# Autocorrelation with ScalarE swaps and exponentials in PSUM, and new instruction orders at the ends of three stages

**Profiler page.** The page is one execution under the profiler, slowest core; times in us unless marked ns, Lnnn a source line. Parts: engine busy times, 40 slices in busy tenths (PEclk is TensorE's granted clock), DMA queues, the critical chain, the costliest instruction groups (busy, mean ns, idle before and its releaser), DMA issues.

```text
span 919.6 us, 22457 instructions
## 1 busy us (share of the span) xinstructions
PE 855.2 (93%) x9192; PEld 692.4 (75%) x9192; DVE 597.6 (65%) x1526; ACT 419.6 (46%) x1078; POOL 265.4 (29%) x316
## 2 busy tenths in 40 slices
PE   6999998897997989899999798999999999999995
PEld 5777776674554777677777687888999898989983
DVE  3555665467896576567776543997377747665776
ACT  4354434344554334255555353543555364526532
POOL 1122222275985641101233246760000100010001
PEclk9999999999999999899999899999999999999998
DMA  6400000132231110000000011230000010000001
GB/s 225 159 20 15 20 16 23 60 93 81 80 100 36 46 40 4 9 27 17 17 17 17 26 36 57 88 122 8 24 1 2 1 47 1 2 2 24 2 2 46
DMA packets 21237, 37.11 MB, mean 40 GB/s; under 512 B 3264, under 2 KB 7488, under 8 KB 20880
## 3 DMA queue, kind: packets, MB, share of 16 engines
q1 hardware_dynamic: 21088, 35.62, 12.7%
q10 hardware_dynamic: 48, 0.07, 0.0%
HBM read 29.16 MB, written 2.10 MB: 34 GB/s over the span
## 4 chain that ended last, share of the span: by engine, by line
PE 73%; DVE 16%; issue 4%; POOL 2%; ACT 2%; DMA 2%; SPq 1%; POOLq 0%; DVEq 0%; ACTq 0%
PE bank L749 17%; PE bank L751 15%; PE bank L750 15%; PE bank L870 6%; PE bank L1142 4%; PE bank L891 3%; DVE tank L2348 3%; PE bank L844 2%; DVE tank L2358 2%; PE bank L875 2%; DVE tank L2263 1%; DVE tank L2134 1%; PE bank L829 1%; PE bank L1005 1%; PE bank L768 1%
## 5 line engine op out<-in xcount | busy, mean ns | idle before, releaser
L749 PE MATMUL bank<-wr,hTl 128*128 128x512 f32 (+3 forms) x472 | 190.6, 404 | 4.7 <-DVE wr L2063 2.3
L751 PE MATMUL bank<-wr,hTh 128*128 128x512 f32 (+3 forms) x472 | 181.5, 384 | 0.0
L750 PE MATMUL bank<-wr,hTh 128*128 128x512 f32 (+3 forms) x472 | 181.2, 384 | 0.0
L2134 DVE TENSOR_REDUCE tank<-bank 128x4 f32<-128x512 f32 x128 | 82.4, 686 | 57.0 <-PE bank L844 57.0
L749 PEld LDWEIGHTS bank<-wr,hTl 128*128 128x128 f32 (+1 forms) x472 | 90.3, 191 | 28.6 <-issue 8.6
L1406 ACT ACTIVATE pT<-bank 128x512 f32<-128x512 f32 x128 | 70.0, 605 | 88.1 <-PE bank L844 88.1
L751 PEld LDWEIGHTS bank<-wr,hTh 128*128 128x128 f32 (+1 forms) x472 | 90.0, 191 | 17.5
L750 PEld LDWEIGHTS bank<-wr,hTh 128*128 128x128 f32 (+1 forms) x472 | 90.4, 192 | 15.5 <-issue 1.2
L870 PE MATMUL bank<-qk 32*128 32x128 f32 x1024 | 75.5, 286 | 19.3 <-DVE tank L2134 8.8
L870 PEld LDWEIGHTS bank<-qk 32*128 32x128 f32 x1024 | 63.4, 188 | 35.9 <-issue 25.0
L875 PE MATMUL bank<-qk 32*128 32x128 f32 x1024 | 75.1, 285 | 0.3 <-DMA qk<-tank 0.3
(11 more groups left out here) (238 smaller groups left out, 1854.3 us busy)
## 6 DMA issues: line engine op xcount, KB each, us to landing
raw<-w_qkv_dram SPq DMA_DIRECT2D x12, 256.0 KB, 2.9
raw<-w_xq_dram SPq DMA_DIRECT2D x16, 192.0 KB, 2.4
raw<-w_xo_dram SPq DMA_DIRECT2D x12, 256.0 KB, 2.8
x_all<-x_dram SPq DMA_DIRECT2D x8, 256.0 KB, 6.4
cin<-ctx_dram SPq DMA_DIRECT2D x8, 256.0 KB, 2.9
cin<-ctxT_dram SPq DMA_DIRECT2D x8, 256.0 KB, 2.9
out_dram<-x_all SPq DMA_DIRECT2D x8, 256.0 KB, 2.0
qk<-extra_dram SPq DMA_DIRECT2D x124, 16.0 KB
```

The lines of the kernel that those rows point to most:

```text
L749: mm(dst, lhs[1], rhs[0], start=start, stop=False)
L750: mm(dst, lhs[0], rhs[1], start=False, stop=False)
L751: return mm(dst, lhs[0], rhs[0], start=False, stop=stop)
L2134: v.tensor_reduce(nm[b % 2][:, at:at + KT], s_bank[n][:, :].rearrange("p (m t) -> p m t", m=KT), AX, ALU.max, negate=True).then_inc(max_re ...
```

**Old kernel.**

| | before |
|---|---|
| median of 3 runs | 920.09 us (919.88 to 921.89) |
| profiled execution / its span | 921.42 us / 919.6 us |
| busy PE, DVE, ACT, POOL | 93%, 65%, 46%, 29% of the span |
| chain that ended last | PE 73%, DVE 16%, issue 4%, POOL 2%, ACT 2%, DMA 2% |
| granted clock of PE, mean | 0.98 |

**Computes.**

```python
def _autocorrelation(Q, K, V):              # per batch and head, L = 128
    corr = ifft(fft(q) * conj(fft(k))).real
    w, idx = top_k(corr, int(2 * log(L)))    # 9 lags of each feature
    w = softmax(w)
    for i in range(topk):
        out += w[i] * v[minimum(idx[i] + pos, L - 1)]
```

**Patch.**

- The even half of each swapped context spectrum (`spec[b][1]`) is written by two ACT instructions of 64 partitions from PSUM, scaled by a column `paired` that is 0 in the two rows without a partner, in place of two SP transfers and POOL's zeroing.
- The exponentials stay in the PSUM bank of the correlation; DVE's `lag_sums` reads them there. The negated maxima are formed by ACT. The bank is free for the next correlation at `lagsum_ready`.
- ACT does `lag_weights(k)` within period k; the last periods and the start of the mixture of experts have a new order on PE, ACT and DVE.
- In the last two batches of each self attention the projection "v" moves one step later.
- The last pair of batches of the last branch uses `bank[s][0]`; its very last batch is normalised by DVE (`last_norm`).

```diff
         M_STEP = (("max", "x", "o", "qT"), ("v", "kT"), ("q",), ("k",))
+        M_STEP_AT_END = (("max", "x", "o", "qT"), ("kT",), ("v",), ())   # i // STEPS in (B - 2, B - 1)
...
+        def ff_bank(trip, s):
+            return bank[s][2] if trip + 1 < TRIPS else bank[s][0]
...
 def correlation(b):                                   # PE
-                    pe.wait_ge(lagexp_ready, b - 1)
+                    pe.wait_ge(lagsum_ready, b - 1)
...
 def context_spectrum(b, i):                           # ACT
-                copy(spec[b][2 * i], bank[0][2 * i][:, :]).then_inc(ctxf_ready, 1)
+                ins = copy(spec[b][2 * i], bank[0][2 * i][:, :])
+                if i == 0:
+                    for n in range(2):
+                        at, other = slice(n * P // 2, (n + 1) * P // 2), slice((1 - n) * P // 2, (2 - n) * P // 2)
+                        ins = av(spec[b][1][at, :], bank[0][0][other, :], ACT.Copy, scale=paired[other, :])
+                ins.then_inc(ctxf_ready, 1)
...
 def lag_exp(b):                                       # ACT
+                av(st[b % 2][:, LAGNEG], top, ACT.Copy, scale=-1.0).then_inc(lagneg_ready, 1)
+                act.wait_ge(lagneg_ready, b + 1)
-                    ins = av(lage[b % 2][:, m * P:(m + 1) * P], corr_bank[b][:, m * P:(m + 1) * P], ACT.Exp,
+                    ins = av(corr_bank[b][:, m * P:(m + 1) * P], corr_bank[b][:, m * P:(m + 1) * P], ACT.Exp,
...
 def mixture_period(k):                                # ACT
-                if k > 2:
-                    lag_weights(k - 1)
                 lag_weightsT(k - 1)
                 lag_exp(k)
                 lag_spectrum(k - 1)
                 if k + 2 < B:
                     x_spectrum(k + 2)
-                    for i in range(2):
-                        context_spectrum(k + 2, i)
+                    context_spectrum(k + 2, 0)
+                if k == B - 2:
+                    xT_split(0, 0, MOE, 2)
+                lag_weights(k)
+                if k + 2 < B:
+                    context_spectrum(k + 2, 1)
...
 # PE, after the last period
-            pe.wait_ge(lagexp_ready, B)
+            base(0, 0)
+            x_to_features(0, 1, MOE, 2)
+            lag_weights_to_lags(B - 1)
             each(gates_and_rank, 0)
-            base(0, 0)
-            lag_weights_to_lags(B - 1)
+            shifted_sum(B - 2)
             base(0, 1)
...
 def top_lags(b):                                      # DVE
-                v.tensor_scalar(st[s][:, LAGNEG], m8[:, :, 0], -1.0, None, ALU.mult)
 def lag_sums(b):
-                    ins = v.scalar_tensor_tensor(out=lage[s][:, at], in0=lagv[s][:, at], scalar=PICKED, in1=lage[s][:, at],
+                    ins = v.scalar_tensor_tensor(out=lage[s][:, at], in0=lagv[s][:, at], scalar=PICKED, in1=corr_bank[b][:, at],
...
+            def last_norm(trip, s):
+                dve.wait_ge(ff_rstd, row_of(trip, s, 2, 1))
+                v.tensor_scalar(xb(trip, s), xb(trip, s), st[s][:, mv][:, 0:1], st[s][:, rs], ALU.subtract, ALU.mult).then_inc(ff_added, 1)
```

More of the change, by code:

```diff
@@ L212, in decoder @@
         plain_hT = nc.alloc_sbuf_tensor_at("plain_hT", [P, KT, SLOTS, 2, P], F32, offset=at_hT)
+        paired = sb("paired", [P, 1])
         xk_split = sb("xk_split", [XD, SLOTS, 2, XT], F32R)
@@ L351, in decoder @@
         ctxf_ready = sem("ctxf_ready")
-        even_swapped = [sem(f"even_swapped{r}") for r in range(RING + 1)]
+        lagneg_ready = sem("lagneg_ready")
         odd_swapped = [sem(f"odd_swapped{r}") for r in range(RING + 1)]
-        zero_rows = sem("zero_rows")
+        paired_ready = sem("paired_ready")
         xf_psum = sem("xf_psum")
@@ L478, in decoder, with kinds @@
         M_STEP = (("max", "x", "o", "qT"), ("v", "kT"), ("q",), ("k",))
+        M_STEP_AT_END = (("max", "x", "o", "qT"), ("kT",), ("v",), ())
         M_BATCH = {"max": -1, "x": 2, "o": -3, "qT": 1, "v": 0, "kT": 1, "q": 2, "k": 2}
+        def kinds(i):
+            return (M_STEP_AT_END if i // STEPS in (B - 2, B - 1) else M_STEP)[i % STEPS]
         def of_step(i, kind):
             b = i // STEPS + M_BATCH[kind]
-            return b if kind in M_STEP[i % STEPS] and 0 <= b < B else None
+            return b if kind in kinds(i) and 0 <= b < B else None
         m_uses = {}
@@ L488, in decoder @@
             for i in range(FIRST, LAST):
-                for kind in M_STEP[i % STEPS]:
+                for kind in kinds(i):
                     if of_step(i, kind) is not None:
@@ L634, in store @@
             def store(trip, s):
-                sp.wait_ge(ff_ready, row_of(trip, s))
+                if (trip, s) == (TRIPS - 1, 1):
+                    sp.wait_ge(ff_added, row_of(trip, s) + 1)
+                else:
+                    sp.wait_ge(ff_ready, row_of(trip, s))
                 sp.dma_start(row(out, trip * SLOTS + s), xb(trip, s)).then_inc(stored[s], 16)
@@ L705, in swapped_rows @@
                         sp.wait_ge(max_loaded[e], 16 * B)
-                sp.wait_ge(ctxf_ready, 2 * b + 1)
-                sp.dma_start(spec[b][1][1:P // 2, :], spec[b][0][P // 2 + 1:P, :]).then_inc(even_swapped[r], 16)
-                sp.dma_start(spec[b][1][P // 2 + 1:P, :], spec[b][0][1:P // 2, :]).then_inc(even_swapped[r], 16)
                 sp.wait_ge(ctxf_ready, 2 * b + 2)
@@ L902, in attention_out @@
                 if l == 0 and b == B - 1:
-                    pe.wait_ge(lagexp_ready, 1)
+                    pe.wait_ge(lagsum_ready, 1)
                 if l == 1 and b == 0:
@@ L1008, in mixture_period @@
             def mixture_period(k):
-                lag_weights_to_lags(k - 1)
+                if k + 1 < B:
+                    lag_weights_to_lags(k - 1)
                 if k + 2 < B:
@@ L1022, in mixture_period @@
                     odd_spectrum(k + 2)
-                if k == B - 1:
-                    pe.wait_ge(lagf_ready, 2 * (B - 1))
-                    x_to_features(0, 1, MOE, 2)
                 if 2 <= k < B - 1:
                     shifted_sum(k - 2)
-                if k >= B - 2:
+                if k == B - 2:
+                    lag_weights_to_lags(k)
                     shifted_sum(k - 1)
@@ L1160, in routes_and_low @@
                 for k in range(KT):
-                    ins = mm(bank[s][2][:, 0:NL], plain_hT[:, k, s, 1, :], w_al[:, k, :], start=k == 0, stop=k == KT - 1)
+                    ins = mm(ff_bank(trip, s)[:, 0:NL], plain_hT[:, k, s, 1, :], w_al[:, k, :], start=k == 0, stop=k == KT - 1)
                 ins.then_inc(mix_psum, 1)
@@ L1165, in low_to_rank @@
                 pe.wait_ge(mixed_ready, mix(trip, s, FF))
-                nc.tensor.transpose(bank[s][2][:, 0:P], low[s], ident[:, :]).then_inc(mixedT_psum, 1)
+                nc.tensor.transpose(ff_bank(trip, s)[:, 0:P], low[s], ident[:, :]).then_inc(mixedT_psum, 1)
             def heads_out(trip, s):
@@ L1171, in heads_out @@
                     pe.wait_ge(raw_loaded[1], loaded_piece(PIECES_REST + 1, 0, 0, PIECES_XV))
-                mm(bank[s][2][:, :], plain_hT[:, KT - 1, s, 0, :], w_bl, start=True, stop=True).then_inc(ff_psum, 1)
+                mm(ff_bank(trip, s)[:, :], plain_hT[:, KT - 1, s, 0, :], w_bl, start=True, stop=True).then_inc(ff_psum, 1)
             def each(step, trip, *args):
@@ L1210, in _ @@
                 mixture_period(k)
-            pe.wait_ge(lagexp_ready, B)
+            pe.wait_ge(lagsum_ready, B - 1)
+            pe.wait_ge(xT_ready[0], halved_x(0, MOE))
+            base(0, 0)
+            pe.wait_ge(lagf_ready, 2 * (B - 1))
+            x_to_features(0, 1, MOE, 2)
+            lag_weights_to_lags(B - 1)
+            pe.wait_ge(lagsum_ready, B)
             pe.wait_ge(w_split, FREE + PIECES_MOE)
             each(gates_and_rank, 0)
-            base(0, 0)
-            lag_weights_to_lags(B - 1)
+            shifted_sum(B - 2)
             base(0, 1)
@@ L1296, in _ @@
                 cross_out(trip, 0, XKV - 1)
-                if behind:
+                if more and behind:
                     each(heads_out, trip - 1)
                 cross_out(trip, 1, XKV - 1)
+            each(heads_out, TRIPS - 2)
             x_to_features(TRIPS - 1, 0, FF, 1)
-            pe.wait_ge(ff_added, row_of(TRIPS - 2, 0))
             routes_and_low(TRIPS - 1, 0)
@@ L1304, in _ @@
             low_to_rank(TRIPS - 1, 0)
-            pe.wait_ge(ff_added, row_of(TRIPS - 2, 1))
             routes_and_low(TRIPS - 1, 1)
@@ L1454, in context_spectrum @@
                     act.wait_ge(shift_ready, 2 * c + i + 1)
-                copy(spec[b][2 * i], bank[0][2 * i][:, :]).then_inc(ctxf_ready, 1)
+                ins = copy(spec[b][2 * i], bank[0][2 * i][:, :])
+                if i == 0:
+                    if b == 0:
+                        act.wait_ge(paired_ready, 3)
+                        for e in range(2):
+                            act.wait_ge(max_loaded[e], 16 * B)
+                    for n in range(2):
```

(60 more changed lines are left out.)

**Estimate beforehand.** PE, DVE and POOL were taken to share the autocorrelation's limit, with the later chain on DVE. Terms of 7.4 + 3.2 + 1.5 + 1 = 13.1 us, the first two halved, gave 7.8, rounded to 9.5: 910.5 us, range 903 to 917.5.

**Effect.** Run time went down by 2.9%.

The changed kernel takes 894.98 us (median of 4 runs, 892.6 to 895.37), the kernel before 919.99 us (4 runs): a ratio of 0.9713, 95% interval 0.9689 to 0.9737, or 25.0 us less. The profiled execution took 892.6 us, its span is 890.8 us, so the two profiles differ by 28.8 us: the profiled run after was the fastest of its runs.

The account below looks back on a forecast made before the run.

Parts of the forecast that it names:

- An instruction of VectorE's selection: Autocorrelation, DVE line L2263: about 0.3 us always, instead of 1.34 us beside POOL products; 3.9 + 3.5 = 7.4 us less.
- The swap by transfer: Autocorrelation, even halves: a 4.44 us transfer on the chain becomes two ScalarE copies of 0.6 us each, 3.2 us less once.
- The small negation: Autocorrelation: it leaves DVE and adds work to ScalarE, which has room; no size of its own was given.
- Only half of these two terms stays: Autocorrelation: of 7.4 us (selection) and 3.2 us (swap) about half, 5.3 us, is kept, as PE and POOL are nearly full.
- 1.7 us more for batches where PE idles: Autocorrelation: the rounding up of the total from 7.8 to 9.5 us for batches where PE idles.
- The attention ends and the filled gap before the mixture: Reordered ends of the self attentions and the gap before the mixture of experts: 1 us less together.
- The end of the kernel: Kernel's end: one DVE instruction of about 0.5 us replaces POOL's step and ScalarE's normalisation; with separate PSUM banks, 1.5 us.
- The other side: Autocorrelation: ScalarE's in-order queue and the held correlation bank stall PE 2 us in six batches, near 924 us; slower: 0.06.

**Why the prediction was right on the cause and wrong on the size.**

The forecast was 9.5 us less, 903 to 917.5 us in its range; measured were 25.0 us less, 895.0 us. That outcome has two main causes of like size. The selection of the nine lags on VectorE reads its exponentials from PSUM and no longer waits for GpSimd; with that alone put back into SBUF the kernel lost 12 us by the medians, and the autocorrelation was 9.6 us longer in its profile. And the projection "v", moved one step later at the end of both self attentions, gives PE work while it waits for the transfers of the extra rows of k (2.7 us before, 1.0 us after at the end of the first attention) and for VectorE's row maxima (2.6 and 0.3 us): with that alone undone the kernel lost 11.5 us, and put alone into the kernel before it won 7.2 us (4.5 to 9.9), 5.4 us of it at the end of the first attention in the traces of both. Two other parts come behind them: with the old order at the end of the autocorrelation alone the kernel lost 8.5 us, with the swap by transfers alone 7 us. Beside the waits that these parts remove, the clock rose: of the 28.8 us between the two profiles 15.8 us are PE's idle time, and 13.0 us the same 9192 matmuls busy for 842.2 in place of 855.2 us, at a mean granted clock of 0.991 for 0.980. The forecast has no term for the clock.

Point by point:

- *An instruction of VectorE's selection that took 1.34 us beside a product of GpSimd takes about 0.3 us when a source lies in PSUM.* Right, throughout: the mean of its 32 instructions fell from 734 to 282 ns. The Trainium skill, "SBUF — State Buffer", section "Who interferes with whom", says that a VectorE instruction with two SBUF inputs contends with a GpSimd instruction that reads SBUF, and that one with at most one SBUF input outside the two-port modes does not; the traces agree, with these two means.
- *The swap by transfer costs 4.44 us once, and two copies of ScalarE replace it for 3.2 us less.* The mechanism was right, and the price of the copies nearly so (0.68 us each, 0.6 us in the estimate). "Once" was wrong: the chain before held two such transfers, 4.44 and 3.05 us, in two batches. With the transfers put back, the chain had 4.41 and 3.06 us of them, and the stretch from the first to the fifth correlation was 6.0 us longer (45.7 for 39.7 us).
- *The small negation leaves VectorE*, priced at nothing. It stood on the chain before with 2.14 us in one batch, ending as a product of GpSimd ended; in three of the eight batches it took 0.17 us. No run moves it alone, so its share stays open.

```profile
267.61 2.14 DVE stats L2244
```

- *Only half of these two terms stays, because PE and GpSimd are nearly full: 5.3 us, and 1.7 us more for batches where PE idles.* This is one of the steps that failed. PE was 9.75 and 10 of 10 us busy in the two windows from 240 to 260 us, but 6.2 to 9.2 us in the three before and the three behind them; it waited 12.7 us in all from 200 to 300 us by the list of waits before, and 3.4 us after. The autocorrelation up to the second attention became 14.6 us shorter, more than the two terms unhalved (10.6). Of this, 9.3 us are PE's idle time (13.35 us before, 4.02 us after); the other 5.2 us are the same matmuls at a mean granted clock of 1.00 for 0.97. The new order of the last periods has a share in it: undone alone it made that stretch 3.6 us longer.
- *The attention ends and the filled gap before the mixture bring 1 us.* This is the other step that failed, a term mis-sized. The end of the first self attention alone became 5.4 us shorter (31.6 to 26.2 us), 4.0 us of it PE's idle time; that of the second became 2.8 us shorter, 1.5 us of it idle time. The order before the mixture, in the same term, is the 3.6 us just named. The forecast shows no row of the attention's end: PE was 7.88 of 10 us busy from 160 to 170 us before, at a mean granted clock of 0.83, behind a wait of 2.7 us for the extra rows.
- *The end of the kernel brings 1.5 us.* It agrees with the 1.3 us between the two profiles; no run takes this part out alone. From the last transposition of the cross attention to the last normalisation's end, 25.1 us became 23.8; the last variance to that end is 1.91 us before and 1.22 us after.
- *The other side, ScalarE's queue stalling PE by 2 us in each of six batches.* It did not come: PE waited 1.8 us for ScalarE's copy `xf` once, and 0.3 and 0.2 us for others, from 200 to 300 us.

Single parts do not add up: the attention order, the exponentials in PSUM, the order before the mixture and the swap by ScalarE, undone one at a time, lose 11.5, 12, 8.5 and 7 us, 39 together, while all of them won 26 by the same ratios. Part of that is overlap. The swap and the selection both hold the first half of the autocorrelation (6.0 and 4.3 us longer, with 6.4 us to be won), the selection and the order both hold its second half (5.3 and 3.5, with 8.1 to be won). Most of the surplus is the clock: in the four profiles PE's idle time is 21.2 us longer in sum than after the change, where 15.8 us were won, but the busy time of the same matmuls is 24.7 us longer, where 13.0 us were won. The mean granted clock was 0.976 to 0.989 in them. Why undoing any one part brings so much of the lower clock back is not shown.

**What to carry to other kernels.**

Look for one instruction that has two durations in the timeline, and ask what the other engine did in the long ones; here, with one operand in PSUM, VectorE's instruction no longer waited for GpSimd (734 to 282 ns in the mean). A stage that is full in its middle can still be won at its two ends: sum the waits of the bounding engine over the whole stage before halving a gain. And price every reordered stretch from its own window: a serial chain of transfers behind a small engine step can be covered by work that may be moved behind it. Split the difference of two profiles into the bounding engine's idle time and its busy time: the second part, 13.0 of 28.8 us here, came with the clock, and no count of removed waits would have found it.

**What the runs showed of the hardware.**

A stretch whose code is the same in all kernels, the first turn of rows of the second attention to the next, took 21.8, 23.3 and 24.5 us in three profiles, and its length goes with the granted clock. Windows of about this stretch after, with the exponentials in SBUF, and with the swap by transfers:

```profile
305.00:327.00 22.00, 18.77 (x101) 15.56 (x101) 17.24 (x48) 4.58 (x10) 9.78 (x14) 1.00 0.16 43
```

```profile
314.80:338.00 23.20, 20.24 (x100) 16.97 (x101) 17.42 (x48) 4.55 (x9) 9.44 (x15) 0.93 0.16 40
```

```profile
310.00:334.50 24.50, 21.57 (x101) 17.92 (x101) 17.47 (x48) 4.55 (x9) 9.79 (x15) 0.86 0.14 38
```

PE's idle before its two turns of the gated rows there is the same in the first and the last of these, 1.55 and 1.40 us after, 1.54 and 1.40 us with the transfers; the clock stayed at 2.4 GHz in the one and was at 1.2 GHz for a part of the other. Up to 2.7 us between two profiles are thus no effect of the waits in the stretch itself. With one profile of each kernel it stays open whether the lower clock there is chance or follows from what came before, which is why the medians, and not single spans, carry the sizes of the whole kernel above.

A copy of four values per partition, SBUF to SBUF on VectorE, seems to wait for GpSimd as well, with one source only. Before, in the chain of waits:

```profile
255.59 2.94 DVE lag L2252
```

It takes 0.17 us in five of the eight batches, and here it lasts longer than two products of GpSimd at 1.27 us and ends as the second of them ends. The change leaves it where it is: after it, one took 3.46 us.
